# A fused cross-attention and mixture-of-experts block on one core: batches 6 and 7 normalised through TensorE transposes, six routing groups, pads on two queues, shared sums reordered, tail sums on VectorE

## The chip, the core and the metric

The kernel runs on one core of a Trainium2 chip. The engines are PE (TensorE), DVE (VectorE), ACT (ScalarE), POOL (GpSimd) and SP (SyncE, which issues transfers); each has its own queue. The metric is the device time of one execution in microseconds, lower is better.

## The reference, cut to what matters

```python
# x (8, 256, 128), ctx (8, 1601, 128)
def attention(q, kv, Wq, Wkv, Wc):                 # 16 heads of 8
    qp = einsum('bld,ed->ble', q, Wq)
    idx = argmax(einsum('bld,bmd->blm', qp, kv), -1)
    mem = take_along_axis(kv, idx[..., None], 1)   # one context row per token
    mk, mv = split(einsum('bld,ed->ble', mem, Wkv), 2, -1)
    attn = softmax(einsum('bhld,bmd->bhlm', heads(qp), mk) * scale, -1)
    return einsum('bld,ed->ble', merge(einsum('bhlm,bmd->bhld', attn, mv)), Wc)
def ffn(x):                                        # 32 experts, top 4 of a token
    scores = softmax(x @ router_w.T + router_bias)
    top, topk_idx = top_k(scores, 4); top = top / top.sum(-1)
    out = sum over the 4 of top * (silu(x @ gate_w[e].T) * (x @ up_w[e].T)) @ down_w[e].T
    return out + silu(x @ sgate_w.T) * (x @ sup_w.T) @ sdown_w.T     # the shared expert
x = x + tanh(g_xattn) * attention(layernorm(x), ctx, ...)
x = x + tanh(g_ffn) * ffn(layernorm(x))
```

## The kernel before

**Attention, a pipeline of 12 steps.** Step c works on batch c in stage 0 (projection, scores), c-1 in stage 1 (argmax, gather of context rows, keys), c-2 in stage 2 (row maxima), c-3 in stage 3 (16 exponentials, first half of the weighted sum, `pv_round(..., 0)`) and c-4 in stage 4 (second half, division by the sum of weights, output product, second layer norm `x1`, `x2`, router logits). With B = 8, steps 10 (`B + 2`) and 11 (`B + 3`) are written apart, since little attention is left in them and the shared expert is worked into them. Each engine's order is the order of calls in `pe_step`, `act_step`, `dve_step`, `pool_step`, `sp_step`; an engine waits at its first unfulfilled semaphore, and all behind it wait too.

**The division.** The weighted sums and their weights' sum lie in `att_raw` in an order of heads that has to be turned. `sp_att` (L242) writes `att_raw` to DRAM in 4 transfers and reads it back in 2 as `att_num` and `att_den`; `dve_att` (L910) inverts 128x256 denominators and multiplies; `pe_out` (L551) takes the result `att_t`.

**Routing.** A group is 4 or 2 tiles of 128 tokens (`GROUPS`, in steps `ROUTE_AT`). `route_ranks` on DVE finds the top four, `pe_ranks` counts tokens of each expert, `route_rows` gives the row in the table `xs_scr` to which each copy of a token goes, `route_weights` the weights. `pool_scatter` (L373) then issues 8 indirect scatters a batch from `pay` (3 batches of buffer, so a batch waits for the one three before). After the last group `route_pads` (L1106) gives each expert's end, from which 32 pads, one 128-row transfer each, fill up `xs_scr` (`pads` L1252: SP issues 24 and, ahead of them, one dump row block; ACT 8), and `route_items` builds the table of 96 items (expert, first row), which SP moves in two small transfers (L1273, L1274).

**Shared expert.** Its hidden size of 512 is cut in 4 chunks and the tokens in 4 parts n of 512. `pe_shared_chunk(n, c)` (L1131) makes two products of 128x512, ACT applies silu, DVE multiplies into `hid_s`, `pe_shared_down` (L1149) makes 16 products of 128x128. ACT copies the result out (`act_shared_out`). Parts 0 and 1 stand in steps 10 and 11. `EARLY` = 3 chunks of part 2 stand ahead of the items (L1191); the rest of parts 2 and 3 is spread into the item loop by `LATE`, one piece every third pair.

**Items.** 96 items in 48 pairs: SP loads the rows of a pair (L1292, behind all pads and scatters), PE transposes (`pe_xs` L1294), gate and up products (`pe_gate_up` L1318, line 1326), ACT silu (L1335), DVE product (L1343), PE down (L1352), ACT scales (L1362), POOL scatters to `y_tok` (L1369), two a pair.

**Tail.** SP loads `y_tok` in 8 parts (L1445); `dve_sum` (L1461) adds the four rows of a token and the shared part for units 0, 1, 3, 4, 6, 7, `pool_sum` (L1471) for units 2 and 5; SP and ACT store.

## Time and profile before

| | before |
|---|---|
| median of 3 runs | 503.19 us (500.88 to 505.89) |
| the profiled execution | 498.01 us |
| its span | 496.1 us |
| PE / DVE / ACT / POOL busy | 369.1 / 292.6 / 205.4 / 243.6 us |
| mean granted TensorE clock | 0.81 of 2.4 GHz |
| HBM read, written | 32.65 MB, 18.16 MB |

Times of rows are microseconds from the start of the span. PE's row entries may stand for more than one record of an instruction: a product of 128x512 in f32 is two records. A row of the windows has its stretch and length, the busy time and count of PE, PE's weight loads, DVE, ACT and POOL, then the granted clock, the busy share of the DMA engines and their GB/s. A granted clock of 1.00 is 2.4 GHz, of 0.50 is 1.2 GHz.

### The profile page before, as it was taken

The numbers are of one execution on the slowest core, as the hardware profiler recorded it, in microseconds if no ns is written. First come the engines' busy times: TensorE is split into PE (matmuls) and PEld (weight loads), VectorE is DVE, ScalarE is ACT, GpSimd is POOL, SyncE is SP. The second block draws the span as 40 slices with busy tenths as digits, with TensorE's granted clock in tenths as the row PEclk, the third lists the DMA queues.
The fourth block names the chain that finished last, engine by engine and source line by source line (L and its number), as shares of the span: only waits on it lengthen the run. The fifth ranks groups of instructions, "written<-read, shape, count | busy, mean of one in ns | idle before, by whom it ended". The sixth has DMA issues, their size and how long they took to land.

```text
span 496.1 us, 6781 instructions
## 1 busy us (share of the span) xinstructions
PE 369.1 (74%) x1848; PEld 202.0 (41%) x1848; DVE 292.6 (59%) x687; ACT 205.4 (41%) x493; POOL 243.6 (49%) x314
## 2 busy tenths in 40 slices
PE   0668889889898997977987984868999989870000
PEld 0233333333333332432423233535898769860000
DVE  1268696988998888589538546444444354420044
ACT  0413146456464464542444561314666556441000
POOL 2234514234241275434544577540777777777732
PEclk9977679898986789576565698589999999996555
DMA  7659562434242252151230232254543333310084
GB/s 187 232 168 240 169 186 88 93 108 84 65 115 53 87 106 65 27 101 51 40 91 22 70 88 80 67 162 111 145 139 94 98 107 98 95 48 27 0 288 135
DMA packets 44020, 52.45 MB, mean 106 GB/s; under 512 B 8966, under 2 KB 35986, under 8 KB 42704
## 3 DMA queue, kind: packets, MB, share of 16 engines
q1 hardware_dynamic: 31520, 32.94, 26.0%
q0 software_dynamic: 5632, 9.99, 6.4%
q10 hardware_dynamic: 6832, 9.11, 5.8%
q8 instruction: 15, 0.25, 0.2%
q14 instruction: 21, 0.17, 0.1%
HBM read 32.65 MB, written 18.16 MB: 102 GB/s over the span
## 4 chain that ended last, share of the span: by engine, by line
PE 43%; DVE 17%; DMA 11%; POOL 10%; issue 6%; SPq 4%; ACT 4%; ACTq 3%; DVEq 0%; POOLq 0%
PE ring L439 10%; POOL y_tok L1369 6%; PE ring L1326 6%; PE ring L449 5%; DVE row_max L863 4%; POOL xs_scr L385 4%; DMA att_den<-att_scr 4%; PE lg L470 3%; PE pv L484 3%; PE lg L1352 3%; DMA y_tok<-wide,stacks 3%; DMA att_scr<-att_raw 2%; DVE att_den L914 2%; SPq L1258 2%; DMA gu_sb<-y_tok 1%
## 5 line engine op out<-in xcount | busy, mean ns | idle before, releaser
L1369 POOL DMA_INDIRECT y_tok<-wide,stacks x96 | 94.9, 989 | 47.7 <-ACT wide L1362 24.2
L863 DVE TENSOR_REDUCE row_max<-ring 128x2 f32<-128x512 f32 x128 | 84.3, 686 | 29.6 <-PE ring L449 28.1
L705 ACT ACTIVATE probs<-lg 128x512 f32<-128x512 f32 x112 | 63.2, 603 | 61.9 <-PE lg L470 58.3
L385 POOL DMA_INDIRECT xs_scr<-pay,pos_i x64 | 62.9, 982 | 27.0 <-issue 17.5
L439 PE MATMUL ring<-wide,q_t 128*128 128x400 f32 (+1 forms) x128 | 71.3, 691 | 1.9 <-ACT q_t L733 0.9
L449 PE MATMUL ring<-k_max,stacks 48*128 48x256 bf16 x256 | 55.6, 317 | 18.8 <-DVE row_max L863 17.5
L348 POOL DMA_INDIRECT mem<-in_ctx_rows,row_at x16 | 16.2, 1010 | 75.6 <-DVE row_at L851 75.3
L1326 PE MATMUL ring<-probs 128*128 128x128 f32 x384 | 51.1, 276 | 1.7 <-ACT probs L1308 1.0
L697 ACT COPY wide<-ring 128x401 f32<-128x401 f32 (+1 forms) x64 | 31.4, 494 | 40.3 <-PE ring L439 40.2
L449 PEld LDWEIGHTS ring<-k_max,stacks 48*128 48x128 bf16 x256 | 21.4, 104 | 65.2 <-DVE row_max L863 39.5
L1326 PEld LDWEIGHTS ring<-probs 128*128 128x128 f32 x384 | 46.7, 192 | 2.6 <-issue 1.8
L470 PE MATMUL lg<-stacks,k_exp 50*128 50x512 bf16 x112 | 44.8, 445 | 1.5 <-ACT probs L705 1.0
L1343 DVE TENSOR_TENSOR probs<-probs,ring 128x256 f32<-128x256 f32 x48 | 20.1, 419 | 41.1 <-ACT probs L1335 39.5
L1362 ACT ACTIVATE wide<-lg,stacks 128x128 f32<-128x128 f32 x96 | 30.1, 364 | 29.7 <-DMA y_tok<-wide,stacks 18.1
L484 PE MATMUL pv<-probs,v_aug 128*32 128x512 f32 x256 | 40.5, 764 | 0.0
L439 PEld LDWEIGHTS ring<-wide,q_t 128*128 128x128 f32 x128 | 27.6, 244 | 29.2 <-issue 13.0
L1352 PE MATMUL lg<-down_sb,probs 128*128 x192 | 30.5, 281 | 10.8 <-DVE probs L1343 10.8
L842 DVE MAX8 top<-wide 128x8 f32<-128x1601 f32 x16 | 29.1, 1816 | 6.3 <-ACT wide L697 6.3
L1352 PEld LDWEIGHTS lg<-down_sb,probs 128*128 128x128 f32 x192 | 25.6, 191 | 15.8 <-issue 15.8
L847 DVE FIND_INDEX8 top_at<-top,wide 128x8 uint32<-128x1601 f32 x16 | 29.1, 1821 | 0.0
L1315 DVE COPY probs<-gu_sb 128x256 f32 x96 | 25.3, 307 | 2.4 <-issue 2.2
L1335 ACT ACTIVATE probs<-ring 128x256 f32<-128x256 f32 x48 | 18.4, 384 | 12.0 <-PE ring L1326 11.7
(157 smaller groups left out, 497.0 us busy)
## 6 DMA issues: line engine op xcount, KB each, us to landing
stacks<-xs_scr SPq DMA_DIRECT2D x96, 72.0 KB
wide<-in_ctx_t SPq DMA_DIRECT2D x8, 800.5 KB, 4.9
gu_sb<-in_gate_up_t ACTq DMA_DIRECT2D x4, 1024.0 KB, 8.1
...
```

Source lines behind the costliest of these rows:

```text
L385: nc.gpsimd.indirect_dma_start(out=xs_scr, out_offset=bass.IndirectOffsetOnAxis(ap=pos_i[:, t, k:k + 1], axis=0), in_=pay[:, t % (RING * L ...
L439: nc.tensor.matmul(ring[:, i % 2, 0:CHUNK[c]], q_t[:, p, 128 * t:128 * t + 128], ctx_sb[:, p, CSTART[c]:CSTART[c] + CHUNK[c]], start=True, ...
L449: last = nc.tensor.matmul(ring[:, 2 + n % 2, 256 * w:256 * w + 256], q_max[:, p, h * L + 128 * t:h * L + 128 * t + 128], k_max[:, p], star ...
L470: nc.tensor.matmul(exp_bank(st, n), k_exp[:, p, 128 * j:128 * j + 128], q_exp[:, p, 512 * c:512 * c + 512], start=True, stop=True).then_in ...
L484: last = nc.tensor.matmul(pv[32 * g:32 * g + 32], v_aug[:, p, j], probs[:, j, 512 * c:512 * c + 512], start=(j == 0), stop=(j == LT - 1))
L697: nc.scalar.copy(score_sb[:, t, CSTART[c]:CSTART[c] + CHUNK[c]], ring[:, i % 2, 0:CHUNK[c]]).then_inc(score_copied, 1)
L705: nc.scalar.activation(probs[:, j, 512 * c:512 * c + 512], exp_bank(st, n), ACT.Exp, scale=DH ** -0.5).then_inc(exp_done, 1)
L863: nc.vector.tensor_reduce(row_max[:, p, t, 2 * hp:2 * hp + 2], ring[:, 2 + n % 2].rearrange("p (w m) -> p w m", w=2), AX.X, ALU.max).then_ ...
L1326: last = nc.tensor.matmul(ring[:, q % 2, 256 * w + 128 * c:256 * w + 128 * c + 128], w_item[:, q % 4, w, HID * c:HID * c + HID], xs_t[:, q ...
L1352: last = nc.tensor.matmul(lg[:, q % 2, 128 * w:128 * w + 128], hid[:, q % 2, w], down_sb[:, bass.ds(experts[w], 1)].rearrange("p o n -> p ...
L1362: nc.scalar.activation(y_sb[:, q % YRING, w], lg[:, q % 2, 128 * w:128 * w + 128], ACT.Copy, scale=xt[:, q % XRING, w, D + 1:D + 2]).then_ ...
L1369: nc.gpsimd.indirect_dma_start(out=y_tok, out_offset=bass.IndirectOffsetOnAxis(ap=xt_u[:, q % XRING, w, D:D + 1], axis=0), in_=y_sb[:, q % ...
```

## The change

- Batches 6 and 7 no longer go through DRAM: `pe_turn` transposes `att_raw` (4 transposes each half) into PSUM, `dve_ratio` inverts 128x32 denominators and multiplies twice 128x128, `pe_back` transposes twice, `act_back` copies to `att_t`. `sp_att` returns at once for them.
- Group (8, 4) becomes (8, 2) and (10, 2): batch 4 is routed in step 9, 5 in 10, 6 in 11, 7 at the end. POOL's scatters of batches 2 to 5 move up a step.
- ACT issues 16 of the 32 pads, and the two table transfers instead of SP; its fourth activation of shared part 0 stands behind 8 pads and the table, 8 more pads behind it.
- The shared chunks of part 0 move into step 11 and behind it; the down product goes to bank `lg` instead of `ring`, in one piece. `EARLY` is 1: two more chunks go into the item loop, at pairs 4 and 7, and all later pieces two places on (the last at pair 46 instead of 40). The first gate/up product waits for the early chunk's hidden rows.
- The eight tail sums are all DVE's, the stores all SP's.

```diff
-GROUPS = [(0, 4), (4, 4), (8, 4), (12, 2), (14, 2)]
-ROUTE_AT = {6: 0, 8: 1, 10: 2, 11: 3, 12: 4}
+GROUPS = [(0, 4), (4, 4), (8, 2), (10, 2), (12, 2), (14, 2)]
+ROUTE_AT = {6: 0, 8: 1, 9: 2, 10: 3, 11: 4, 12: 5}
 STAGES = 5
-EARLY = 3
-POOL_UNITS = (2, 5)
-DVE_UNITS = (0, 1, 3, 4, 6, 7)
...
         def sp_att(sp, st):
+            if st.on(4) and st.b(4) >= SHORT:
+                return
...
             pool_rstd(pool, st)
-            if st.c < B + 3:
+            if st.c < B + 2:
                 pool_scatter(pool, st.c - 7, 0)
+            if st.c == B + 1:
+                pool_scatter(pool, 2, 1)
+                pool_weights(pool, 2)
+                pool_keys(pool, st)
+                pool_scatter(pool, 3, 0)
+                pool_rstd2(pool, st)
+                pool_scatter(pool, 3, 1)
+                return
             if st.c == B + 2:
-                pool_scatter(pool, st.c - 7, 1)
-                pool_weights(pool, 2)
                 pool_scatter(pool, 4, 0)
                 pool_scatter(pool, 4, 1)
+                pool_weights(pool, 3)
                 pool_rstd2(pool, st)
                 pool_scatter(pool, 5, 0)
                 pool_scatter(pool, 5, 1)
                 return
             if st.c == B + 3:
-                pool_weights(pool, 3)
-                pool_scatter(pool, 6, 0)
+                pool_weights(pool, 4)
+                pool_scatter(pool, 6, 0, (0, 1, 2))
                 pool_rstd2(pool, st)
+                pool_scatter(pool, 6, 0, (3,))
                 pool_scatter(pool, 6, 1)
-                pool_weights(pool, 4)
+                pool_weights(pool, 5)
                 pool_scatter(pool, 7, 0)
...
+        def pe_turn(pe, b, r):
+            at = b - SHORT
+            pe.wait_ge(pv_copied, 2 * b + r + 1)
+            if r == 0 and at == 0:
+                pe.wait_ge(max_reduced, 16 * B)
+            elif r == 0:
+                pe.wait_ge(att_ready, b)
+            for t in range(LT):
+                for w in range(2):
+                    m = 2 * r + w
+                    last = nc.tensor.transpose(ring[:, 2 + t, 128 * m:128 * m + 128],
+                                               att_raw[:, r, 256 * w + 128 * t:256 * w + 128 * t + 128], ident[:, :])
+            last.then_inc(att_turned, 1)
+        def dve_ratio(dve, b):
+            at = b - SHORT
+            dve.wait_ge(att_turned, 2 * at + 2)
+            if at:
+                dve.wait_ge(att_back, at)
+            den = att_den[:, 0:2 * H].rearrange("p (a j) -> p a j", j=4)
+            nc.vector.reciprocal(den, ring[:, 2:4].rearrange("p t (m j v) -> p (t m) j v", j=4, v=32)[:, :, :, DH]).then_inc(att_ratio, 1)
+            dve.wait_ge(att_ratio, (LT + 1) * at + 1)
+            for t in range(LT):
+                nc.vector.tensor_tensor(att_num[:, D * t:D * t + D].rearrange("p (j d m) -> p m j d", j=4, d=DH),
+                                        ring[:, 2 + t].rearrange("p (m j v) -> p m j v", j=4, v=32)[:, :, :, 0:DH],
+                                        den[:, 4 * t:4 * t + 4].unsqueeze(3).broadcast_to([128, 4, 4, DH]), ALU.mult).then_inc(att_ratio, 1)
+        def pe_back(pe, b):
+            pe.wait_ge(att_ratio, (LT + 1) * (b - SHORT + 1))
+            for t in range(LT):
+                last = nc.tensor.transpose(ring[:, 2, 128 * t:128 * t + 128], att_num[:, D * t:D * t + D], ident[:, :])
+            last.then_inc(att_back, 1)
+        def act_back(act, b):
+            act.wait_ge(att_back, b - SHORT + 1)
...
                 pv_round(pe, st, 4, 1)
-                pe_exp(pe, st, (0, 8))
-                pe_ranks(pe, st, 2)
-                pe_exp(pe, st, (8, 12))
+                pe_turn(pe, B - 2, 0)
+                pe_turn(pe, B - 2, 1)
+                pe_ranks(pe, st, 3)
+                pe_exp(pe, st, (0, 4))
+                pe_back(pe, B - 2)
+                pe_exp(pe, st, (4, 8))
+                pe_out(pe, st)
+                pe_exp(pe, st, (8, 11))
                 pv_round(pe, st, 3, 0)
-                pe_exp(pe, st, (12, 16))
+                pe_x2(pe, st)
+                pe_exp(pe, st, (11, 16))
+                pe_logits(pe, st)
+                pe_turn(pe, B - 1, 0)
+                pv_round(pe, Step(B + 3), 4, 1)
+                return
+            if st.c == B + 3:
+                pe_ranks(pe, st, 4)
+                pe_turn(pe, B - 1, 1)
+                pe_back(pe, B - 1)
                 pe_out(pe, st)
-                pv_round(pe, Step(B + 3), 4, 1)
                 pe_shared_chunk(pe, 0, 0)
                 pe_shared_chunk(pe, 0, 1)
                 pe_x2(pe, st)
+                pe_logits(pe, st)
                 pe_shared_chunk(pe, 0, 2)
-                pe_logits(pe, st)
+                pe_ranks(pe, Step(B + 4), 5)
                 pe_shared_chunk(pe, 0, 3)
-                return
-            if st.c == B + 3:
-                pe_ranks(pe, st, 3)
-                pe_out(pe, st)
-                pe_shared_down(pe, 0, (0, 2))
-                pe_x2(pe, st)
-                pe_logits(pe, st)
-                pe_shared_down(pe, 0, (2, 4))
...
                 act_att(act, st, 4, 1)
-                act_exp(act, st, (0, 4))
-                act_weights(act, 2)
-                act_exp(act, st, (4, 16))
+                act_exp(act, st, (0, 2))
+                act_back(act, B - 2)
+                act_weights(act, 3)
+                act_exp(act, st, (2, 8))
+                act_exp(act, st, (8, 11))
                 act_att(act, st, 3, 0)
+                act_x2(act, st)
+                act_exp(act, st, (11, 16))
+                act_pay(act, st)
+                act_weights(act, 4)
                 act_att(act, Step(B + 3), 4, 1)
-                act_shared_chunk(act, 0, 0)
-                act_shared_chunk(act, 0, 1)
-                act_x2(act, st)
-                act_pay(act, st)
-                act_shared_chunk(act, 0, 2)
-                act_shared_chunk(act, 0, 3)
                 return
             if st.c == B + 3:
-                act_weights(act, 3)
+                act_back(act, B - 1)
+                act_shared_chunk(act, 0, 0)
                 act_x2(act, st)
+                act_shared_chunk(act, 0, 1)
                 act_pay(act, st)
-                act_weights(act, 4)
+                act_weights(act, 5)
+                act_shared_chunk(act, 0, 2)
...
-                route_rows(dve, 2)
-                dve_att(dve, st)
+                route_ranks(dve, 3)
+                dve_ratio(dve, B - 2)
+                route_rows(dve, 3)
+                dve_x1(dve, st)
+                route_weights(dve, 3)
+                dve_x2(dve, st)
+                dve_logits(dve, st)
+                route_ranks(dve, 4)
+                return
+            if st.c == B + 3:
+                route_weights(dve, 4)
+                route_rows(dve, 4)
+                dve_ratio(dve, B - 1)
                 dve_x1(dve, st)
                 dve_x2(dve, st)
                 dve_shared_chunk(dve, 0, 0)
+                dve_logits(dve, st)
+                route_ranks(dve, 5)
                 dve_shared_chunk(dve, 0, 1)
-                dve_logits(dve, st)
-                route_ranks(dve, 3)
+                route_rows(dve, 5)
+                route_pads(dve)
+                route_weights(dve, 5)
                 dve_shared_chunk(dve, 0, 2)
-                route_rows(dve, 3)
-                route_weights(dve, 3)
-                return
-            if st.c == B + 3:
-                dve_att(dve, st)
+                route_items(dve)
                 dve_shared_chunk(dve, 0, 3)
-                dve_x1(dve, st)
-                dve_x2(dve, st)
-                dve_logits(dve, st)
-                route_ranks(dve, 4)
-                route_rows(dve, 4)
-                route_pads(dve)
-                route_weights(dve, 4)
-                dve_shared_chunk(dve, 1, 0)
-                route_items(dve)
-                dve_shared_chunk(dve, 1, 1)
-                dve_shared_chunk(dve, 1, 2)
-                dve_shared_chunk(dve, 1, 3)
+                for c in range(SHC):
+                    dve_shared_chunk(dve, 1, c)
                 return
             b = 2 * (c % 2)
-            if n == 0 and c < 2:
+            if n == 0 and c == 0:
                 pe.wait_ge(exp_done, 16 * B)
+                pe.wait_ge(score_copied, 8 * B)
+                pe.wait_ge(ffn_loaded, FFN_LOADS * 16)
+            elif n == 0 and c == 1:
                 pe.wait_ge(max_reduced, 16 * B)
-                pe.wait_ge(score_copied, 8 * B)
-                if c == 0:
-                    pe.wait_ge(ffn_loaded, FFN_LOADS * 16)
-            elif c < 2:
-                pe.wait_ge(sh_copied, n)
+                pe.wait_ge(att_ready, B)
             else:
...
             pe.wait_ge(sh_hid, SHC * (n + 1))
+            if n:
+                pe.wait_ge(sh_copied, n)
             for t in range(*span):
                 for c in range(SHC):
-                    last = nc.tensor.matmul(ring[:, 0, 128 * t:128 * t + 128], hid_s[:, c, 128 * t:128 * t + 128], sdown_sb[:, c],
+                    last = nc.tensor.matmul(lg[:, 0, 128 * t:128 * t + 128], hid_s[:, c, 128 * t:128 * t + 128], sdown_sb[:, c],
                                             start=(c == 0), stop=(c == SHC - 1))
...
+        def act_table(act):
+            act.wait_ge(items_ready, 1)
+            act.dma_start(item_row[0:1, 0:128], item_i[:, 0:1]).then_inc(items_loaded, 16)
+            act.dma_start(item_row[0:1, 128:256], item_i[:, 1:2]).then_inc(items_loaded, 16)
         def sp_items(sp):
             sp.wait_ge(pad_loaded, 16)
             sp.dma_start(xs_scr[E * CAP:E * CAP + 128], pad).then_inc(dump_set, 16)
             sp.wait_ge(pad_ready, 1)
-            pads(sp, mybir.EngineType.SP, 0, 8)
-            sp.wait_ge(items_ready, 1)
-            sp.dma_start(item_row[0:1, 0:128], item_i[:, 0:1]).then_inc(items_loaded, 16)
-            sp.dma_start(item_row[0:1, 128:256], item_i[:, 1:2]).then_inc(items_loaded, 16)
-            pads(sp, mybir.EngineType.SP, 8, 8)
-            pads(sp, mybir.EngineType.SP, 16, 8)
+            for first in (0, 8):
+                pads(sp, mybir.EngineType.SP, first, 8)
...
             for c in range(EARLY):
                 pe_early_chunk(pe, c)
-            pe.wait_ge(sh_copied, 2)
             pe.wait_ge(items_loaded, 32)
             pe_xs(pe, 0)
-            pe.wait_ge(sh_hid, SHC * 2 + 2)
+            pe.wait_ge(sh_copied, 2)
+            pe.wait_ge(sh_hid, SHC * 2 + EARLY)
             for q in range(PAIRS + 1):
...
+            act_pads(act, 16, 8)
+            act_table(act)
+            act_shared_chunk(act, 0, 3)
+            act_pads(act, 24, 8)
             act_shared_out(act, 0)
             for c in range(SHC):
                 act_shared_chunk(act, 1, c)
-                if c == 0:
-                    act_pads(act, 24, 8)
             act_shared_out(act, 1)
             act_items(act)
-            act_tail(act)
...
             dve_items(dve)
             dve.wait_ge(shared_added, 4)
-            for i, u in enumerate(DVE_UNITS):
-                dve_sum(dve, i, u)
+            for u in range(NT // 2):
+                dve_sum(dve, u, u)
```

What this does to the order on PE, the end of step 10 to the first item. The rows of `misc<-wc_sb,att_t` are the attention output of a batch (6, then 7 in before), `sgate_sb`/`sup_sb` a shared chunk, `sdown_sb` the shared down products, `misc<-mask` the ranks of a group. Before, from batch 7's output product on:

```order
L556 MATMUL misc<-wc_sb,att_t 128x128 [waits rank_read,att_ready]
L556 MATMUL misc<-wc_sb,att_t 128x128
L1153 MATMUL ring<-sdown_sb,stacks 128x128 [waits sh_hid]
L1153 MATMUL ring<-sdown_sb,stacks 128x128 x7
L582 MATMUL misc<-ident,x 128x128 [waits x1_ready,x2_ready]
L582 MATMUL misc<-ident,x 128x128
L589 MATMUL misc<-router_sb,x_all 128x32 [waits x2_t_ready]
L589 MATMUL misc<-router_sb,x_all 128x32
L1153 MATMUL ring<-sdown_sb,stacks 128x128 [waits sh_hid]
L1153 MATMUL ring<-sdown_sb,stacks 128x128 x7
L599 MATMUL misc<-mask,tri_bf 128x64 [waits logit_ready,mask_ready]
L601 MATMUL misc<-mask,ones_bf 128x32
```

After, from the transposes that stand ahead of that product (it is line 567 there):

```order
L604 MATMUL ring<-ident,att_num 128x128 [waits att_ratio]
L604 MATMUL ring<-ident,att_num 128x128
L567 MATMUL misc<-wc_sb,att_t 128x128 [waits rank_read,att_ready]
L567 MATMUL misc<-wc_sb,att_t 128x128
L1206 MATMUL ring<-x_all,sgate_sb 128x512 [waits ffn_loaded,score_copied,exp_done]
L1207 MATMUL ring<-x_all,sup_sb 128x512
L1206 MATMUL ring<-x_all,sgate_sb 128x512 [waits att_ready,max_reduced]
L1207 MATMUL ring<-x_all,sup_sb 128x512
L635 MATMUL misc<-ident,x 128x128 [waits x1_ready,x2_ready]
L635 MATMUL misc<-ident,x 128x128
L642 MATMUL misc<-router_sb,x_all 128x32 [waits x2_t_ready]
L642 MATMUL misc<-router_sb,x_all 128x32
```

In front of batch 7's output product there are now transposes; behind it stand two whole chunks ahead of the transposes of `x2`, and no down products stand beside them any more (one chunk follows them, ahead of the ranks).

The order on ACT at the same time. `stacks<-ring` is a shared chunk's activation, `top_exp` the routing's exponential, `xs_scr<-wide` a pad, `stacks<-item_i` the table. Before, from the routing exponential of the last group on, with the first of 8 pads:

```order
L772 ACTIVATE top_exp<-top_diff 128x8 [waits weight_ready,diff_ready]
L1168 ACTIVATE wide<-ring,tgf 128x512 [waits sh_out]
L1163 ACT_TABLE_LOAD [waits sh_hid]
L1163 ACTIVATE stacks<-ring 128x512 [waits sh_done]
L1254 TENSOR_LOAD wide [waits pad_loaded,pad_ready]
L1258 ISA
L1258 DMA xs_scr<-wide 128x144
```

After, from the same exponential to the activation behind the pads (7 more pads, each with a register row, are left out between):

```order
L833 ACTIVATE top_exp<-top_diff 128x8 [waits diff_ready]
L1225 ACT_TABLE_LOAD [waits sh_hid]
L1225 ACTIVATE stacks<-ring 128x512 [waits sh_done]
L1314 TENSOR_LOAD wide [waits pad_loaded,pad_ready]
L1318 ISA
L1318 DMA xs_scr<-wide 128x144
...
L1318 DMA xs_scr<-wide 128x144
L1329 DMA stacks<-item_i 1x128x1 [waits items_ready]
L1330 DMA stacks<-item_i 1x128x1
L1225 ACTIVATE stacks<-ring 128x512 [waits sh_hid,sh_done]
```

The shared output copy no longer stands ahead of the pads, and the activation of chunk (0, 3) stands behind eight pads and the two table transfers.

## Rows read from the trace of the kernel before

**Rows 1.** The page's fourth part: the chain that ended last, shares by engine
```profile
PE 43%; DVE 17%; DMA 11%; POOL 10%; issue 6%; SPq 4%; ACT 4%; ACTq 3%; DVEq 0%; POOLq 0%
```

**Rows 2.** Windows: stretch, length, busy us (count) of five engines, clock, DMA share, GB/s
```profile
310.50:320.80 10.30, 9.19 (x33) 6.56 (x34) 3.92 (x20) 3.59 (x6) 4.99 (x7) 0.51 0.14 44
320.80:327.60 6.80, 3.88 (x10) 1.60 (x9) 4.10 (x17) 1.68 (x3) 5.28 (x6) 1.00 0.73 215
327.60:331.00 3.40, 3.16 (x4) 0.67 (x3) 0.25 (x1) 0.21 (x1) 1.17 (x2) 0.51 0.59 176
331.00:343.00 12.00, 9.62 (x48) 6.17 (x49) 4.74 (x10) 3.24 (x6) 0.00 (x0) 1.00 0.34 95
```

**Rows 3.** Timeline of POOL: start, length, what, idle before and its releaser
```profile
347.76 0.99 POOL L1369 DMA_INDIRECT y_tok<-wide,stacks  x1 [18.69 <-ACT wide L1362]
...
470.67 0.98 POOL L1369 DMA_INDIRECT y_tok<-wide,stacks  x1 [0.30 <-issue]
```

**Rows 4.** Timeline of DVE and ACT, batches 5 to 7 and pads
```profile
260.09 1.75 DVE L914 RECIPROCAL att_den<-att_den 128x256 f32<-128x256 f32 x1 [6.42 <-DMA att_den<-att_scr]
...
286.44 1.75 DVE L914 RECIPROCAL att_den<-att_den 128x256 f32<-128x256 f32 x1 [4.25 <-DMA att_den<-att_scr]
288.23 0.43 DVE L916 TENSOR_TENSOR att_t<-att_num,att_den 128x256 f32<-128x256 f32 x1
...
312.83 0.23 DVE L942 TENSOR_TENSOR logits<-misc,bias_sb 128x64 f32<-128x64 f32 x1 [2.30 <-PE misc L589]
...
317.67 0.18 DVE L1108 TENSOR_TENSOR wide<-misc,tab 128x32 uint32<-128x32 f32 x1
...
276.93 0.59 ACT L718 COPY att_raw<-pv 128x512 f32<-128x512 f32 x1 [4.36 <-PE pv L484]
...
291.34 0.59 ACT L718 COPY att_raw<-pv 128x512 f32<-128x512 f32 x1 [2.43 <-PE pv L484]
```

**Rows 5.** Timeline of PE, batch 7's output product to the first gate/up product
```profile
304.35 1.22 PE L556 MATMUL misc<-wc_sb,att_t 128*128 128x128 f32 x4 [4.50 <-DVE att_t L916]
...
310.58 0.68 PE L582 MATMUL misc<-ident,x 128*128 128x128 f32 x2 [2.38 <-DVE x L936]
...
327.31 1.74 PE L1146 MATMUL ring<-x_all,sgate_sb 128*128 128x512 f32 x2 [2.92 <-DVE stacks L1176]
...
332.17 3.84 PE L1153 MATMUL ring<-sdown_sb,stacks 128*128 128x128 f32 x32 [1.41 <-DVE stacks L1176]
...
342.79 1.13 PE L1326 MATMUL ring<-probs 128*128 128x128 f32 x8 [0.55 <-ACT probs L1308]
```

**Rows 6.** Timeline of the issuing queues of SP and ACT: pads, loads of rows
```profile
318.81 3.98 SPq L1258 DMA_DIRECT2D xs_scr<-wide  x8
...
339.21 94.46 SPq L1292 DMA_DIRECT2D stacks<-xs_scr  x96
...
321.94 3.89 ACTq L1258 DMA_DIRECT2D xs_scr<-wide  x8
```

**Rows 7.** Timeline of PE in the item loop, gate/up products and two chunks
```profile
347.96 1.06 PE L1326 MATMUL ring<-probs 128*128 128x128 f32 x8
...
349.52 1.06 PE L1326 MATMUL ring<-probs 128*128 128x128 f32 x8
...
380.28 1.02 PE L1188 MATMUL ring<-x_all,sgate_sb 128*128 128x512 f32 x2
...
388.21 1.02 PE L1188 MATMUL ring<-x_all,sgate_sb 128*128 128x512 f32 x2
```

**Rows 8.** Timeline of DVE in the tail
```profile
476.68 0.69 DVE L1465 TENSOR_TENSOR wide<-gu_sb 128x512 f32<-128x512 f32 x1 [28.14 <-DMA gu_sb<-y_tok]
...
478.21 0.68 DVE L1465 TENSOR_TENSOR wide<-gu_sb 128x512 f32<-128x512 f32 x1
...
483.84 1.37 DVE L1467 TENSOR_TENSOR wide<-wide 128x256 f32<-128x256 f32 x1
...
489.21 0.42 DVE L1469 TENSOR_TENSOR wide<-wide 128x256 f32<-128x256 f32 x1
```

45 lines of the change are left out of this document (15 added, 30 removed).

## The prediction

> **What bounds the kernel now.** The profiled execution took 498.01 us: a span of 496.1 and 1.9 around it. The median of the runs shown is 503.19 (500.88 to 505.89), 5.2 above it. I make the sum against the profiled one and take it off the median. A measurement of this kernel can tell about 1% (5 us) from no change.
>
> I read the page's chain first: no engine bounds the whole, PE leads with 43% [rows 1]. So I went through the span stage by stage, in the timelines of the engines. From 347.8 to 471.7 GpSimd issues the 96 scatters of expert results. The first starts at 347.76, the last at 470.67 [rows 3]: 122.91 over 95 steps is 1.294 each, an issue of 0.98 and 0.30 between. The reader is to see that this stage is a fixed 124 us hanging on one instant, the first expert result; the change touches no scatter of it. Behind it come 24.4 us of tail. All that counts is therefore when the first gate/up product starts (342.79 [rows 5]), and the tail.
>
> Ahead of that product two things run side by side. One is data: the loads of routed rows begin at 339.21, behind the last of SP's 24 pads [rows 6]. The other is PE's shared expert: chunk at 327.31, down products 332.17, three early chunks at 1.72 each (a chunk is two products, 1.74 each at half clock), finished about 341: 332.17 + 3.84 + 3 x 1.72 [rows 5]. They are less than 1 us apart. Taking away only one moves nothing.
>
> **The change, part by part.** Times "new" are estimates on the old clock of the trace.
>
> Batch 6, attention. Its second half is copied out at 276.93 + 0.59 = 277.5, and only at 286.44, after 4.25 us of idle for the DRAM trip, may VectorE invert (1.75, then 0.42) [rows 4]. New: four transposes behind that copy (two took 0.68 at half clock [rows 5], so 0.8 to 1.4), a reciprocal of 32 columns and two products of 128. No such row exists; a 64-column add took 0.23, the old pair 2.2 in all [rows 4]. I take 0.9, near the small rows, since each instruction is small. Then two transposes and a ScalarE copy, 0.8. That gives 280.6 in place of 288.7. But the output product stands behind eight exponentials, and starts at 282. Batch 6's logits come at 290, seven early.
>
> Batch 7. Its second attention round now stands behind those logits and four transposes, so its copy (old 291.34 [rows 4]) ends at 295.2, 3.3 later. Transposes, ratio, back transposes and copy: 3.1. Output product 298.3; old 304.35 [rows 5], so 6.0 early. From there to the pad rows took 13.5 (317.67 + 0.18 [rows 4]). New: GpSimd no longer keeps the inverse deviation waiting (saves 2), but two shared chunks stand ahead of the x2 transposes: 5.7 with one at each clock (3.45 at 1.2 GHz, as at 327.31; 1.72 at 2.4). Behind the transposes, 16 down products (3.8) no longer stand ahead of the ranks. I get 12.2: pad rows at 310.5, 7.3 early.
>
> Six groups. A routing of batch 4 moves a step earlier, 4.2 us of VectorE and a stop of PE. It lies inside the 6.42 us in which VectorE waited for batch 5's DRAM trip before 260.09 [rows 4]. Nothing on the path; were the cover gone, 4.2. It also frees GpSimd: batches 2 to 5 scatter earlier, so the last eight scatters follow the last positions at once.
>
> Data side. Eight pads took SP 3.98, ScalarE 3.89 [rows 6]. SP has 16 after a register load, done 320; ScalarE's last 8 go at 322.1. The last scatters: 311.2 + 8 x 1.27 + 2.3 landing = 323.7. With a pad's landing the loads of routed rows can begin at 324 in place of 339.21: 15 early.
>
> PE side, and this is what ends last. ScalarE now does 8 pads and two table transfers before the fourth activation of shared half 0: 0.9 + 3.9 + 1.2 + 0.6, then 0.7 of VectorE: 7.4. So PE stands idle from 311 and begins the down products at 317.9. They cost 3.7 at full clock (x32 in 3.84 [rows 5]); after the idle they run at 1.2 GHz first, 5.1. Then four chunks at 1.72 with 0.1 of waits, 1.5 for the last activation and product, 3.7 down, one early chunk 1.7, and 1.6 for its activation, which the first gate/up now waits for: 338.4. Before it was 342.79. Gain 4.4. The removed pair of early chunks (3.4) is in this; without it the gain would be 1.
>
> The two chunks go into the item loop, at pairs 4 to 10. Pairs around a chunk there ran 3 in 7.93 (380.28 to 388.21 [rows 7]), GpSimd's 3 pairs take 7.76. So at most 0.2 a chunk, behind a lead of some 4 us won on pairs 0 to 3 at 1.56 each (347.96 to 349.52 [rows 7]) against GpSimd's 2.59: nothing. Cover gone, 0.6.
>
> Tail. VectorE gets 8 units instead of 6: each 1.53 alone (476.68 to 478.21 [rows 8]). 8 x 1.53 from 476.68 is 488.9; the six ended at 489.6, since beside GpSimd's sums an add of 0.42 took 1.37 [rows 8]. Gain 0.7 (bounds: -0.5 if the last load is late, +1). The Trainium skill, page "SBUF — State Buffer", section Who interferes with whom, says a VectorE instruction with two SBUF inputs contends with a GpSimd one that reads SBUF. The trace agrees, with the 1.37; by the rule no slow add is left. Were the slow adds of another cause and stayed, eight units at the old mean of 2.16 would take 17.3, and the tail would be 4.4 longer in place of 0.7 shorter.
>
> Sum: 4.4 + 0.7 = 5.1. 498.01 - 5.1 = 492.9 for the profiled execution, 503.19 - 5.1 = 498.1 against the median.
>
> **The rivals.**
> A, forecast: the shared chain on PE ends last, the first product 3 to 8 us early. For it: its terms are rows of the same instructions.
> B, full clock: PE is busy enough around 298 and 318 to be granted 2.4 GHz. Pad rows at 308.5, the chain 26.2 behind them (A's 27.9 less 1.4 of down products and 0.3), first product 334.7: 8.1 + 0.7 early, 494.4. For it: 331 to 343 was at full clock through idle gaps of 1.4 [rows 2]. Against: 310.5 to 320.8 was at half clock though PE was busy 9.2 of 10.3 us.
> C, the pads collide: SP and ScalarE issue side by side, and the rings fill. The shared stage already held the DMA engines at 0.73 from 320.8 to 327.6 with one queue at a time [rows 2]. If ScalarE's first eight take twice as long, the fourth activation is 3.9 later: 502.0. It decides from 5.1 us of delay. The Trainium skill, page "DMA: Bandwidth & Descriptors", section Issuing engines are not separate DMA queues, says both queues run on the same 16 engines and a second one saves sequencer time only. By it the data side gains less than my 15 us; no run here has both queues on pads at once.
> D, slower: the idle of 7 us on PE leaves the clock at 1.2 GHz through the whole chain. 16.0 us of work (3.7 + 6.9 + 3.7 + 1.7) become 32.0, less the 1.4 counted and 0.5 of waits that vanish: +14.1, 512.2. It decides from 5.1 us of work at half clock. For it: 10.3 us in a row at half clock at 310.5, behind a gap. Against: at 331 the clock came back after one busy stretch [rows 2]. The Trainium skill, page "TensorE: Matmul & The Clock Gate", section What's actually happening, says "the default state is throttled, and activity releases the throttle"; the trace agrees at 327.6, half clock after 2.9 us idle.
> E, the attention path buys nothing: exponentials and the second round end where they did, pad rows within 2 us of before, first product no earlier: about 503. For it: batch 7's copy is 3.3 later in my own sum.
>
> **How the numbers follow.** A 0.50, B 0.20, C 0.12, D 0.12, E 0.06. The time is A's: 498.1. A reaches from 495 to 500, over half of it more than 1% faster: 0.28 faster, 0.22 within. B all faster: 0.20. C and E within: 0.18. D slower 0.10, within 0.02. Faster 0.48, same 0.42, slower 0.10. The range takes A, B, C and E: 491 (B with the 0.5% by which the runs scatter) to 504.
>
> **What would show it.** In the changed profile: pad rows near 310.5 (308 to 314); PE idle some 6 us before the half-0 down products; the first loads of routed rows 8 us or more ahead of PE's first transpose; first gate/up at 338.4; GpSimd's 96 scatters again in 123 us; VectorE's sums with no slow add. Wrong if the loads end last, if pad rows come after 315, if ScalarE's eight pads take over 5 us, if the clock stays at half past 325, or if the scatters show gaps in the first 40 us.

## The result and the profile after

| | before | after |
|---|---|---|
| median of the runs | 504.54 us (500.88 to 517.32, 4 runs) | 487.06 us (483.74 to 497.75, 4 runs) |
| the profiled execution | 498.01 us | 485.93 us |
| its span | 496.1 us | 484.1 us |
| PE / DVE / ACT / POOL busy | 369.1 / 292.6 / 205.4 / 243.6 us | 367.8 / 291.5 / 206.6 / 237.1 us |
| mean granted clock | 0.81 | 0.818 |

The ratio is 0.9655 (95% interval 0.955 to 0.976): 17 us faster, where 5.1 were forecast, and 487.06 lies below the range of 491 to 504. Between the two profiled executions it is 12.1 us. Ratios, here and below, leave out executions more than 1.5% above the fastest of their kernel; means, where I give them, take all.

The fourth part of the page after, the chain that ended last. It answers to [rows 1]:

```profile
PE 51%; DVE 19%; DMA 8%; issue 6%; POOL 5%; ACT 5%; ACTq 3%; SPq 1%; DVEq 1%; POOLq 0%
```

POOL's share fell from 10% to 5% and PE's rose from 43% to 51%; that says little about where the time went. So again stage by stage. The timeline of PE after, the same places as [rows 5]:

```profile
294.84 1.22 PE L567 MATMUL misc<-wc_sb,att_t 128*128 128x128 f32 x4 [0.46 <-ACT att_t L611]
...
298.64 1.02 PE L1206 MATMUL ring<-x_all,sgate_sb 128*128 128x512 f32 x2
...
305.77 1.02 PE L1207 MATMUL ring<-x_all,sup_sb 128*128 128x512 f32 x2
313.72 6.09 PE L1215 MATMUL lg<-sdown_sb,stacks 128*128 128x128 f32 x32 [6.93 <-DVE stacks L1238]
...
328.09 3.84 PE L1215 MATMUL lg<-sdown_sb,stacks 128*128 128x128 f32 x32 [1.41 <-DVE stacks L1238]
...
335.10 1.13 PE L1388 MATMUL ring<-probs 128*128 128x128 f32 x8 [1.24 <-DVE stacks L1268]
```

The output product of batch 7 stands at 294.84 in place of 304.35, the first gate/up product at 335.10 in place of 342.79. Between them is the forecast idle of PE, 6.93 us, and behind it 32 down products that take 6.09 us where the next 32 take 3.84. The windows after show the clock there, with the columns of [rows 2]:

```profile
306.80:313.70 6.90, 0.00 (x0) 0.00 (x0) 3.21 (x16) 0.60 (x1) 4.85 (x6) 0.85 0.80 233
313.70:319.70 6.00, 5.98 (x33) 5.98 (x34) 0.00 (x0) 0.00 (x0) 2.85 (x3) 0.60 0.76 226
319.70:335.10 15.40, 12.75 (x55) 7.28 (x55) 5.03 (x11) 4.62 (x8) 0.00 (x0) 1.00 0.46 112
```

The clock fell to half in the idle stretch and came back during the down products: most of them ran at 1.2 GHz, what follows at 2.4. The queues of ScalarE and SP after, answering to [rows 6]:

```profile
306.85 4.07 ACTq L1318 DMA_DIRECT2D xs_scr<-wide  x8
310.96 0.64 ACTq L1329 DMA_DIRECT2D stacks<-item_i  x1
311.63 0.62 ACTq L1330 DMA_DIRECT2D stacks<-item_i  x1
312.35 0.60 ACT L1225 ACTIVATE stacks<-ring 128x512 f32<-128x512 f32 x1 [6.25 <-issue]
313.20 3.93 ACTq L1318 DMA_DIRECT2D xs_scr<-wide  x8
```

```profile
306.88 9.23 SPq L1318 DMA_DIRECT2D xs_scr<-wide  x16
319.47 26.47 SPq L1354 DMA_DIRECT2D stacks<-xs_scr  x34
```

The activation of chunk (0, 3) waits 6.25 us behind eight pads and the table. The loads of routed rows begin at 319.47, 15.6 us ahead of the first gate/up product; they are no longer what is late. In the tail, VectorE after (as [rows 8]):

```profile
469.62 0.69 DVE L1521 TENSOR_TENSOR wide<-gu_sb 128x512 f32<-128x512 f32 x1 [28.40 <-DMA gu_sb<-y_tok]
...
481.44 0.42 DVE L1525 TENSOR_TENSOR wide<-wide 128x256 f32<-128x256 f32 x1
```

Put together, from one profiled execution to the other:

| stretch | before | after | change |
|---|---|---|---|
| to the transpose of batch 7's row maxima | 272.93 | 270.63 | -2.30 |
| from there to the first gate/up product | 69.86 | 64.47 | -5.39 |
| from there to the start of the last scatter of results | 127.88 | 128.23 | +0.35 |
| from there to the first tail sum | 6.01 | 6.29 | +0.28 |
| VectorE's sums | 12.95 | 12.24 | -0.71 |
| from the last sum's end to the span's end | 6.47 | 2.24 | -4.23 |
| sum | 496.1 | 484.1 | -12.0 |

The transpose of the row maxima of batch 7 is the last point ahead of which the change should do nothing to PE's path. I use it below as the zero of time. Two lines were not in my sum: 2.30 us ahead of it, and 4.23 us behind the last sum.

### The profile page after: what moved, and what is told of

It is laid out like the page before. It is cut to its first block, busy times and chain, and to the rows that moved or that the text cites. A ratio compares the mean times of both kernels' runs of the same rounds, so it can differ in the third digit from the quotient of the medians.

```text
span 484.1 us, 6835 instructions
## 1 busy us (share of the span) xinstructions
PE 367.8 (76%) x1869; PEld 202.9 (42%) x1869; DVE 291.5 (60%) x706; ACT 206.6 (43%) x496; POOL 237.1 (49%) x308
## 4 chain that ended last, share of the span: by engine, by line
PE 51%; DVE 19%; DMA 8%; issue 6%; POOL 5%; ACT 5%; ACTq 3%; SPq 1%; DVEq 1%; POOLq 0%
PE ring L450 10%; PE ring L1388 6%; PE pv L495 5%; POOL y_tok L1431 5%; DVE row_max L927 5%; PE ring L460 5%; DMA att_den<-att_scr 4%; PE lg L481 3%; PE lg L1414 3%; DMA att_scr<-att_raw 2%; DVE att_den L978 2%; PE lg L1215 2%; DVE top_at L911 2%; DVE top L906 1%; PE ring L1251 1%
## 5 line engine op out<-in xcount | busy, mean ns | idle before, releaser
L460 PE MATMUL ring<-k_max,stacks 48*128 48x256 bf16 x256 | 57.1, 323 | 16.6 <-DVE row_max L927 15.4
L450 PE MATMUL ring<-wide,q_t 128*128 128x400 f32 (+1 forms) x128 | 68.0, 660 | 2.0 <-ACT q_t L794 0.9
L495 PE MATMUL pv<-probs,v_aug 128*32 128x512 f32 x256 | 42.5, 796 | 0.7 <-issue 0.6
L450 PEld LDWEIGHTS ring<-wide,q_t 128*128 128x128 f32 x128 | 26.5, 235 | 27.8 <-issue 11.5
```

Source lines behind the costliest of these rows:

```text
L450: nc.tensor.matmul(ring[:, i % 2, 0:CHUNK[c]], q_t[:, p, 128 * t:128 * t + 128], ctx_sb[:, p, CSTART[c]:CSTART[c] + CHUNK[c]], start=True, ...
L460: last = nc.tensor.matmul(ring[:, 2 + n % 2, 256 * w:256 * w + 256], q_max[:, p, h * L + 128 * t:h * L + 128 * t + 128], k_max[:, p], star ...
L495: last = nc.tensor.matmul(pv[32 * g:32 * g + 32], v_aug[:, p, j], probs[:, j, 512 * c:512 * c + 512], start=(j == 0), stop=(j == LT - 1))
```

## The experiments

### Is the lead at the start luck, and what is the end

The lead of 2.3 us is there at 85 us already. The timeline of PE, first before, then after:

```profile
72.06 3.04 PE L439 MATMUL ring<-wide,q_t 128*128 128x401 f32 x4
```

```profile
71.18 1.61 PE L450 MATMUL ring<-wide,q_t 128*128 128x401 f32 x4
```

The same four products take 3.04 and 1.61 us. The window of before says why, a granted clock of 0.51 with PE busy throughout:

```profile
71.60:74.80 3.20, 3.20 (x7) 1.17 (x4) 2.92 (x6) 1.28 (x4) 0.05 (x1) 0.51 0.61 248
```

The kernel before, unchanged:

> The kernel before once more, unchanged. Between the two profiled executions 2.3 us of the lead were there at 85 us already (row maxima's transpose at 87.65 before, 85.34 after), in a stretch the change does not touch: the clock was at half from 71.6 to 74.8 in the one and not in the other. Theory L (luck of an execution): the half-clock stretch at 71.6 is not fixed, here that transpose comes within 84.5 to 88.5. Theory F (fixed by the program): again 87.65 within 0.2. Also open: 5.0 us between the last store landed (491) and the end of the span (496.1). Theory T (the tail of before makes it: GpSimd's sums or ScalarE's stores): again over 4 us. Theory L: under 2 us in this one. Ratio to before 1.00 within 0.01.

Measured: ratio 0.994 (0.970 to 1.018). The transpose for the second batch came at 89.25 in place of 87.65, that of batch 7 at 285.01 in place of 272.93. So the clock's half stretches fall differently in each execution, and this one was 12 us later at the zero of time; the 2.3 us between the first two profiles mean nothing. Theory L holds for the start (89.25 lies outside the band I gave; the scatter is wider than I thought). The end is another matter: the last sum ended at 498.22 and the span at 504.7, 6.48 us. That is fixed, theory T.

The changed kernel once more:

> The changed kernel once more, for its time on the same chip. Both theories: ratio to before 0.965 (0.955 to 0.976 was measured). Theory L: the transpose at 85.34 may move by some us. Theory T: under 2.5 us from the end of the last sum to the end of the span (2.24 in the first one).

Measured: ratio 0.992 (0.978 to 1.007), six executions from 487.7 to 503.5. The profiled one reached the zero of time at 286.27, 15.6 us later than the first, and from there took 211.2 us to its end (213.5 in the first). From last sum to end 2.22. Both theories had asked for a ratio of 0.965, and that lies outside the interval: the 17 us of the first measurement did not come again.

The tail of before in the changed kernel:

```diff
-            for u in range(NT // 2):
-                dve_sum(dve, u, u)
+            for i, u in enumerate(DVE_UNITS):      # 0, 1, 3, 4, 6, 7
+                dve_sum(dve, i, u)
...
+            for i, u in enumerate(POOL_UNITS):     # 2, 5
+                pool_sum(pool, i, u)
+            act_tail(act)
```

> The changed kernel with the tail of before: GpSimd sums units 2 and 5, ScalarE stores them, VectorE the other six. My forecast priced the tail at 0.7 us, by the sums alone. Theory T: GpSimd's sums or ScalarE's stores cost 4 us more at the very end, so this is 4.5 to 5 us slower than the changed kernel (about 0.974 of before) and its span ends over 4 us behind the last landed store. Theory L (the end was a matter of that execution): 0.7 us slower, 0.967 of before, and the span ends within 2.5 us of the last sum.

And the new tail in the kernel before:

```diff
-POOL_UNITS = (2, 5)
-DVE_UNITS = (0, 1, 3, 4, 6, 7)
+POOL_UNITS = ()
+DVE_UNITS = tuple(range(8))
```

> The kernel before with only the tail changed: VectorE does all eight sums, SP all stores. Theory T: 4.5 to 5 us faster than before, ratio 0.990. Theory L: 0.7 us, ratio 0.999. The slow adds of the tail (1.37 for one that takes 0.42 alone) should be gone in both.

Measured: from the last sum to the end 6.49 with the old tail, 2.27 with the new. From the start of the last scatter to the end of the span the kernel before took 25.43 and, the second time, 25.55; with only its tail changed it took 20.72. The changed kernel took 20.77 and 20.73, with the old tail 26.13. So the tail is worth 4.7 us in the kernel before and 5.4 in the changed one. That is read from traces; the times do not show it. The changed kernel with the old tail came to 1.000 of before (0.990 to 1.011), where theory T gave 0.974 and theory L 0.967; the kernel before with the new tail to 1.005 (0.994 to 1.016), where T gave 0.990 and L 0.999. Single executions scatter by more than 5 us, more than the effect.

Which half of the tail does it? ScalarE stores, VectorE sums:

```diff
+            for u in (2, 5):
+                act.wait_ge(result_ready, u + 1)
+                store_unit(act, u)
```

> The changed kernel, VectorE still making all eight sums, but ScalarE storing units 2 and 5. In the three profiles with the old tail 6.47 to 6.49 us lie between the end of VectorE's last sum and the end of the span, in the three with the new tail 2.22 to 2.27; these figures do not move with the clock, so one look tells. Theory P (GpSimd's sums make the 4.2 us): 2.2 to 2.6 here. Theory S (a store issued by ScalarE makes them): 6.4 to 6.5 here.

GpSimd sums, SP stores:

```diff
-                sp.wait_ge(result_ready, u + 1)
+                if u in POOL_UNITS:
+                    sp.wait_ge(pool_result, POOL_UNITS.index(u) + 1)
+                else:
+                    sp.wait_ge(result_ready, DVE_UNITS.index(u) + 1)
                 store_unit(sp, u)
```

> The other half: GpSimd sums units 2 and 5, but all stores are issued by SP. Theory P: 6.4 to 6.5 us from the last sum's end to the span's end. Theory S: 2.2 to 2.6. Both: slow adds of 0.8 to 1.4 on VectorE, beside GpSimd's sums.

Measured: 2.23 and 6.49. Theory P: GpSimd's sums. (In the second kernel 26.16 from the last scatter to the end, so 5.4 again.) Is one instruction of GpSimd enough? Three small kernels add one of them behind the last scatter of the changed kernel:

```diff
+            pool.wait_ge(y_loaded[0], 16)
+            nc.gpsimd.memset(wide[:, 5120:5124], 0.0).then_inc(presets, 1)
```

> The changed kernel with one GpSimd memset of four columns behind its last scatter, once the first load of the tail has landed. It has shown that GpSimd's sums make 4.24 us at the very end (6.47 in place of 2.23 from the last sum to the end of the span), though they end 16 us ahead of it. Theory 1 (any computing instruction of GpSimd in the tail does it): 6.4 to 6.5. Theory 2 (it takes their size or their number, or their reads): 2.2 to 2.3.

```diff
+            pool.wait_ge(y_loaded[2], 16)
+            nc.gpsimd.tensor_tensor(wide[:, 5120:5124], y_in[:, 4, 0, 0:4], y_in[:, 4, 2, 0:4], ALU.add).then_inc(presets, 1)
```

> The changed kernel with one GpSimd addition of 128x4 at the tail, once unit 2 has been loaded; its result is not used. Theory K (the kind of instruction: an addition of two SBUF operands on GpSimd brings the 4.24 us, a memset does not): 6.4 to 6.5 us from the last sum's end to the span's end. Theory Z (size or number): 2.2 to 2.3.

```diff
+            pool.wait_ge(y_loaded[2], 16)          # unit 2 alone
+            nc.gpsimd.tensor_tensor(wide[:, 5120:5632].rearrange("p (t k d) -> p t k d", t=2, k=2), y_in[:, 4:6, :, :][:, :, 0:2], y_in[:, 4:6, :, :][:, :, 2:4], ALU.add).then_inc(presets, 1)
```

> The changed kernel with one GpSimd addition of the size of the first one in the old tail (128x512), its result unused, and no others. Theory K: 6.4 to 6.5 us at the end. Theory Z: 6.4 to 6.5 too if size does it, 2.2 to 2.3 if it takes the chain of six additions. Beside it an addition of VectorE should be slow, by 0.4 to 0.9 us.

Measured: 2.26, 2.23 and 2.22 us from the last sum to the end. I read that as neither a kind of instruction nor its size, which was wrong, as is seen below. (Beside the full-size addition one add of VectorE took 1.50 us, where it takes 0.42 alone.) I then tried the semaphores and the number:

```diff
+            nc.gpsimd.memset(wide[:, 5120:5124], 0.0).then_inc(pool_summed, 1)
+            pool.wait_ge(pool_summed, 1)
+            nc.gpsimd.memset(wide[:, 5120:5124], 0.0).then_inc(pool_result, 1)
```

> The changed kernel with no sum on GpSimd, but two memsets of four columns in the tail that signal the two semaphores of the old tail (pool_summed, pool_result). Theory M (two more semaphores in use make the 4.24 us, in what the program does behind its last store): 6.4 to 6.5 us from the last sum's end to the span's end. Theory N (the number or chain of additions): 2.2 to 2.3.

```diff
+            for i, u in enumerate((2, 5)):         # six additions, results unused
+                ...
```

> The changed kernel with six GpSimd additions in the tail, sized and chained as in the old one, results unused, signalling a semaphore that the kernel uses anyway; VectorE still makes all eight sums. Theory N: 6.4 to 6.5 us. Theory M: 2.2 to 2.3.

Measured: 2.23 with two semaphores, and 3.4 with six additions: neither figure I had foreseen for the latter. Measured from the end of GpSimd's last addition, the timeline of GpSimd shows, first in the kernel before, then with six unused additions:

```profile
485.87 0.78 POOL L1481 TENSOR_TENSOR wide<-wide 128x256 f32<-128x256 f32 x1
```

```profile
475.80 1.65 POOL L1562 TENSOR_TENSOR wide<-wide 128x256 f32<-128x256 f32 x2
```

486.65 to the end at 496.1 is 9.45 us; 477.45 to the end at 486.9 is 9.45 us too. The other three with the old sums give 9.47 (495.23 to 504.7), 9.47 (497.43 to 506.9) and 9.48 (474.52 to 484.0). Where GpSimd computes last at an earlier point, the end does not hang on it: with one full addition it ends at 492.58, and 9.45 later is 502.0, but VectorE's last store carries the span to 504.2; with the tiny one 482.92 + 9.45 = 492.4 against 493.6. So one rule fits all twenty profiles: the span ends 9.45 us behind GpSimd's last addition, or 2.2 to 2.3 us behind VectorE's last sum, whichever is later.

What fills the 9.45 us is an instruction at the end of GpSimd's own queue, a `DRAIN`, one of those with which every engine ends the program. The rows give its length in ns and its start in us: first before, then with the one memset, then in the changed kernel.

```profile
L63 POOLq DRAIN  x1: 10057/10057/10057, 485.8 to 485.8; - x1
L63 SPq DRAIN  x1: 13/13/13, 491.7 to 491.7; - x1
```

```profile
L64 POOLq DRAIN  x1: 9358/9358/9358, 480.1 to 480.1; - x1
```

```profile
L64 POOLq DRAIN  x1: 24662/24662/24662, 448.9 to 448.9; - x1
L64 SPq DRAIN  x1: 13/13/13, 483.9 to 483.9; - x1
```

Before, it ends at 495.9, which is 9.2 us behind GpSimd's last addition (486.65) and 0.2 ahead of the end of the span; SP had come to its own end at 491.7. With the memset it ends at 489.4, again 9.2 behind (480.18). In the changed kernel it ends at 473.5, 9.2 behind the last scatter (463.33 + 0.98), and long ahead of SP at 483.9. In all twenty profiles it ends 9.2 us behind whatever GpSimd did last. So what counts is when GpSimd's last instruction ends, not its kind, size or semaphores. The three kernels with one instruction and the one with two semaphores had theirs too early to show at the end of the span, and are no evidence against a single instruction; no kernel was run with a single late one. The sums did not end 16 us ahead of the span, as one of my expectations says, but 9.5. Why this instruction takes 9.2 us is not shown.

Beside GpSimd's sums VectorE's adds were slow as in [rows 8]. In the kernel with six unused additions:

```profile
471.25 1.37 DVE L1523 TENSOR_TENSOR wide<-wide 128x256 f32<-128x256 f32 x1
...
478.04 0.43 DVE L1523 TENSOR_TENSOR wide<-wide 128x256 f32<-128x256 f32 x1
```

The first lies beside an addition of GpSimd, the second behind the last of them. By what the Trainium skill says on the page "SBUF — State Buffer", section Who interferes with whom, a VectorE instruction with two SBUF inputs contends with a GpSimd one that reads SBUF; the trace agrees, with 1.37 against 0.43.

### The path to the first gate/up product

Three early chunks again:

```diff
-EARLY = 1
+EARLY = 3
```

> The changed kernel with three shared chunks ahead of the items again instead of one. Theory A (PE's shared chain ends last): first gate/up 3.4 us later, 66 to 68 us behind the transpose of batch 7's row maxima. Rival (data side ends last): unchanged, 62.7 to 64.5. In the item loop nothing changes for either, 122.9 to 123.3 us from the first to the last scatter.

Measured: 68.49 us from the zero of time to the first gate/up product, loop 123.05 from first to last scatter. The twelve profiles whose order up to there is that of the changed kernel give 62.65 to 66.78, mean 64.7. So 3.8 later, for 3.4 of work (66 to 68 were expected). Counted from the pad rows, which takes out the scatter ahead of them, it is 32.9 against 28.6 to 29.9. PE's shared chain ends last, as forecast.

Batch 7 through DRAM again:

```diff
-            if st.on(4) and st.b(4) >= SHORT:      # sp_att
+            if st.on(4) and st.b(4) == SHORT:
...
-                pe_turn(pe, B - 1, 0)
...
-                pe_turn(pe, B - 1, 1)
-                pe_back(pe, B - 1)
...
-                act_back(act, B - 1)
...
-                dve_ratio(dve, B - 1)
+                dve_att7(dve)                      # inverts 128x256 and multiplies, as dve_att
```

> The changed kernel with batch 7 divided through DRAM as before; batch 6 stays on the transposes. From the last copy of att_raw to the output product it took 13.0 us before and 3.3 in the changed kernel. Theory A (this path is what brings the pad rows earlier): copy to output product 11 to 13 again, pad rows 43 to 45 us behind the transpose of batch 7's row maxima in place of 34 to 35, first gate/up 8 to 10 later (72 to 74 behind that transpose). Rival E (the path is covered by other work): pad rows under 3 us later.

PE in that kernel:

```profile
293.26 0.19 PE L656 MATMUL misc<-mask_sum,ones_bf 128*128 128x64 bf16 x1
305.23 1.22 PE L567 MATMUL misc<-wc_sb,att_t 128*128 128x128 f32 x4 [11.77 <-DVE att_t L974]
```

Measured: from the last copy to the output product 11.9 us, PE idle for 11.77 of them, pad rows 44.7 us behind the zero of time, first gate/up 74.5. That is 9.8 us later than the mean, and 7 later than the kernel before, which at least put shared chunks into that gap. In this one profile the transposes of batch 7 carry the gain; without them the new order of the shared sums would be a loss. The transposes of batch 6 and the sixth routing group were not tried alone.

The activation ahead of the pads:

```diff
-            act_pads(act, 16, 8)
-            act_table(act)
             act_shared_chunk(act, 0, 3)
+            act_pads(act, 16, 8)
+            act_table(act)
...
-                route_items(dve)
                 dve_shared_chunk(dve, 0, 3)
+                route_items(dve)
```

> The changed kernel with the activation and the product of chunk (0, 3) ahead of ScalarE's pads and of the item table. My step: PE stands idle 6.9 us ahead of the part-0 down products only because that activation stands behind eight pads and two transfers. If so (theory A), the idle falls to 2 us or so, the down products may keep the full clock (3.8 instead of 6.1), and the first gate/up product comes 58 to 60 us behind the transpose of batch 7's row maxima instead of 62.7 to 64.5; the time falls by 4 to 7 us, ratio to before 0.97. Rival (data side): the loads of routed rows then end last, first gate/up no more than 2 us earlier, same time as the changed kernel within noise (0.98).

```profile
318.06 3.84 PE L1215 MATMUL lg<-sdown_sb,stacks 128*128 128x128 f32 x32 [1.41 <-DVE stacks L1238]
...
329.80 2.08 PE L1206 MATMUL ring<-x_all,sgate_sb 128*128 128x512 f32 x2 [4.46 <-DVE stacks L1238]
331.67 1.92 PE L1207 MATMUL ring<-x_all,sup_sb 128*128 128x512 f32 x2
```

```profile
323.95 3.85 ACTq L1318 DMA_DIRECT2D xs_scr<-wide  x8
327.85 0.69 ACT L1230 ACTIVATE wide<-lg,tgf 128x512 f32<-128x512 f32 x1 [10.56 <-issue]
```

Measured: the down products start after 1.41 us of idle and keep the full clock, as theory A said; but the first gate/up product comes at 66.0, not 58 to 60. The copy of part 0's sums and the activations of part 1 now stand behind the same 16 pads, for 10.56 us. PE waits 4.46 there instead, and then runs at half clock (2.08 for a product of 1.02). The ratio is 0.984 (0.978 to 0.990), not 0.97. These are the rival's figures, but not by its cause: the loads begin at 329.61, 15 us ahead. What binds is ScalarE's queue as a whole. Hence:

```diff
-            act_pads(act, 16, 8)
-            act_table(act)
             act_shared_chunk(act, 0, 3)
             act_pads(act, 24, 8)
...
-            for first in (0, 8):
+            pads(sp, mybir.EngineType.SP, 0, 8)
+            act_table(sp)
+            for first in (8, 16):
                 pads(sp, mybir.EngineType.SP, first, 8)
```

(the product of chunk (0, 3) ahead of `route_items`, too)

> The run before showed that ScalarE's queue is what the shared chain waits for: with the activation moved ahead of the pads the idle of 6.9 us came back as 4.5 us before the third chunk of part 1 and as half clock behind it. Here ScalarE keeps eight pads only, behind that activation (they lie in the 3.8 us of the down products), and SP issues 24 and the table. Theory Q (ScalarE's queue is the bound): no idle of PE over 2 us from the ranks to the first gate/up product, that product 58 to 60 us behind the transpose of batch 7's row maxima (62.7 to 64.5 in the changed kernel), SP's loads begin 12.5 us or so ahead of it in place of 15; time 4 to 6 us under the changed kernel, ratio to before 0.97. Rival (data side): SP's 24 pads and the table end last, first gate/up at 62 or later, no gain.

```profile
317.78 3.84 PE L1215 MATMUL lg<-sdown_sb,stacks 128*128 128x128 f32 x32 [1.41 <-DVE stacks L1238]
...
329.90 3.84 PE L1215 MATMUL lg<-sdown_sb,stacks 128*128 128x128 f32 x32 [1.41 <-DVE stacks L1238]
...
336.64 0.41 PE L1364 MATMUL pv<-ident,stacks 128*128 128x128 f32 x2 [1.18 <-DMA stacks<-xs_scr]
337.60 1.39 PE L1390 MATMUL ring<-probs 128*128 128x128 f32 x8 [0.55 <-ACT probs L1372]
```

Measured: no idle of PE over 1.41 us, first gate/up at 59.1, and PE waits for rows again, by 1.18: the two sides end together. Theory Q holds in the trace, though the loads were 3.6 us ahead (not 12.5: SP started them at 334.03). The ratio to before is 0.984 (0.974 to 0.994), not the 0.97 that it gave. Beside it the changed kernel, and both once more:

> The changed kernel a third time, beside the one with eight ScalarE pads and the kernel before on one chip. Theory A with the tail's 4.7 us: 7.5 to 9 us under before in the mean of the executions, ratio 0.98 to 0.985, since the first result's 17 us came from fast executions of the one and slow ones of the other. Rival: the 17 us are real, ratio 0.965.

> The version with eight ScalarE pads once more. In the first profile it ended 209.2 us behind the transpose of batch 7's row maxima, the changed kernel 211.2 to 215.7. Theory Q: 208 to 211 again, and a mean time 3 to 5 us under the changed kernel. Rival: the gain is one execution's clock, 212 to 215, means equal within 2 us.

> The changed kernel beside it. Theory A with the tail: mean 7.5 to 9 us under before. Rival: 17 us under.

| | ratio to before, same chip | mean of six | zero of time to the end of the span |
|---|---|---|---|
| eight ScalarE pads | 0.984 (0.974 to 0.994) | 490.5 | 209.2 |
| changed kernel beside it | 0.984 (0.975 to 0.994) | 489.7 | 215.2 |
| eight ScalarE pads, again | 0.969 (0.959 to 0.978) | 490.3 | 209.2 |
| changed kernel beside it | 0.980 (0.974 to 0.987) | 492.2 | 214.8 |

In the profile this version is 2.0 to 6.0 us shorter behind the zero of time than the four of the changed kernel (211.2 to 215.2). Its mean time is 490.4 over 12 executions against 491.7 over 22: the right sign, but too small a difference for their scatter. Beside the changed kernel on one chip its mean was 0.8 us higher the first time and 1.9 lower the second, where theory Q gave 3 to 5 lower. That it beats the changed kernel is seen in the trace and not settled in the time. The changed kernel itself had means 10.0 and 10.5 us under before on the same chips (499.7 and 502.7): more than the 7.5 to 9 expected, and far from 17.

### How large the change is

Over all executions of the two programs: before 502.3 us (55, from 487.6 to 517.3), after 491.7 (22, from 483.7 to 503.6). Their standard deviations are 6.2 and 5.7, so the difference is 10.6 us with a standard error of 1.5 (6.2 over the root of 55 and 5.7 over that of 22, squared and added). The four ratios of the changed kernel were 0.966, 0.992, 0.984 and 0.980. Behind the zero of time the two profiles of before took 223.2 and 219.7 us, the four of after 211.2 to 215.2: means of 221.4 and 213.7, so 7.7 us. Ahead of it, three profiles with the old order reach that point at 272.9 to 285.0, mean 279.4; seventeen with the new one at 265.2 to 291.4, mean 278.6. I can show 7.7 us in places; the other 3 of the 10.6 are within two standard errors, and what they are stays open.

## Why the prediction was right and wrong

**The place was right.** "PE side, and this is what ends last": from the zero of time to the first gate/up product 67.5 before (three profiles) and 64.7 after (twelve), a gain of 2.8; it was 5.4 between the first two profiles and 4.4 in my sum, all of one size with what one execution can scatter there (66.4 to 69.9, 62.7 to 66.8). My 338.4 is 65.5 us from the old zero, the measured mean 64.7. That is closer than its parts: my pad rows at 310.5 are 37.6 behind the old zero, the mean of the twelve is 35.4, and the stretch behind them was longer than mine. Two misses cancel in part.

**Its terms.** Pad rows: forecast 7.3 us early, measured 8.3 (43.7 to 35.4 from the zero). All of it is there at batch 7's output product (32.5 to 24.2). From that product to the pad rows I made 12.2 of 13.5; the terms I listed give 12.9 (3.45 and 1.72 for the two chunks are 5.2, not 5.7), and the twelve took 11.3. But the three profiles of before took 13.3, 10.2 and 10.2 there, 11.2 in the mean, so on that stretch nothing was gained. My copy of batch 7 was 0.8 too late (292.15 is 21.5 behind the zero, my 295.2 was 22.3), and from copy to output product I took 3.1, measured 2.69. The stretch from pad rows to first gate/up was 27.9 in my sum and 29.3 in the mean of the twelve: the idle (6.9) was right; in the first profile the down products took 6.09 and not 5.1, since the half clock lasted almost to their end, and PE stopped 1.1 behind the pad rows (305.73 to 306.79), not 0.5. The item loop took its 123 us, the two chunks moved into it cost nothing.

**The step that failed** is the tail: "the six ended at 489.6 ... Gain 0.7". The sums themselves gained exactly that, 0.71. But VectorE did not set the end. GpSimd did: its closing `DRAIN` put the end of the span 9.45 us behind its last addition, and so 6.47 behind VectorE's last sum, where 2.24 are left without GpSimd's sums. The tail was worth 4.7 us, not 0.7. The rows had shown the gap: VectorE's last add ended at 489.63 [rows 8] and the span at 496.1. The 6.47 us between them stood in no term of my sum.

**The range** failed by its scatter. I widened case B by 0.5%; one execution of this program scatters by 1.2% (6.2 us), and the median of the first four lay 4.6 below the mean of all 22, that of before 2.2 above the mean of its 55. With 4.4 + 4.7 the same sum would have given 494.1, still above 487.06 and 2.4 above the mean of 491.7. So the first median's 17 us is in large part luck of the executions.

**The rivals.** B came by half: PE had the full clock by 298.64 (1.02 us for a product) and the pad rows came 35.4 us behind the zero, near B's 35.6 and not A's 37.6; but the down products ran at half clock. That the first profile has the first gate/up product 7.7 us early, near B's 8.1, is the chance lead of 2.3. C (pads collide) did not: ScalarE's first eight pads took 4.07 us beside SP's in place of 3.89, though the DMA engines were busy at 0.80, and SP's sixteen 9.23 where eight took 3.98 [rows 6]. By what the Trainium skill says on the page "DMA: Bandwidth & Descriptors", section Issuing engines are not separate DMA queues, both queues run on the same 16 engines and a second one saves sequencer time only. The trace agrees in that the issue is what was split; the loads of rows then led the first gate/up product by 15.6 us, where they had led it by 3.6, and the path did not need that. D did not: the clock came back within the down products. E was refuted by the kernel with batch 7 through DRAM, 9.8 us.
